# A recommender on one core: the matmuls of two dense layers take both halves of the activations at once, and the second tile's steps move

### What is the reference?

```python
fm = emb_table[jnp.arange(N_CAT)[None, :], cat_idx]          # 26 rows of 128
h = jax.nn.relu(dense_x @ Wd1 + bd1)                         # 13 -> 512
h = jax.nn.relu(h @ Wd2 + bd2)                               # 512 -> 256
dense = jax.nn.relu(h @ Wdf + bdf)                           # 256 -> 128
Z = jnp.concatenate([fm, dense[:, None, :]], axis=1)
S = jnp.einsum('bie,bje->bij', Z, Z)
x = jnp.concatenate([S[:, iu, ju], dense], axis=-1)          # 351 pairs + 128
x = jax.nn.relu(x @ Wt1 + bt1)                               # t1: 479 -> 1024
x = jax.nn.relu(x @ Wt2 + bt2)                               # t2: 1024 -> 1024
x = jax.nn.relu(x @ Wt3 + bt3)                               # t3: 1024 -> 512
x = jax.nn.relu(x @ Wt4 + bt4)                               # t4: 512 -> 256
return jax.nn.sigmoid(x @ Wo + bo)
```

### What does the change do?

In t2 and t3, each block now takes two matmuls: the high weights meet the high and the low activations in one 512-column matmul, whose two results land in the two halves of the accumulator's bank, and the low weights meet the high activations in a 256-column matmul that adds to the first half. ScalarE then copies the second half with the bias added to a new tile `cross`, VectorE adds `cross` to the first half, ScalarE writes the high half of the output from the sum, and VectorE the low half. `NEXT_AT` places the first tile's steps as before, and the second tile's steps, the regroups and the stacks from a start `at` that depends on the part.

```diff
-NEXT_AT = [(6, 8, 9, 10, 11, 12, 14, 14, 15, 16, 17, 18, 19, 19, 20, 21) for _ in PARTS]
-
-NEXT_AT[0] = (9, 10, 12, 13, 14, 15, 16, 16, 17, 18, 18, 19, 20, 20, 21, 22)
+def next_at(number):
+
+    first = (6, 8, 9, 10, 11, 12) if number else (9, 10, 12, 13, 14, 15)
+    at = (16, 14, 15, 15, 16, 16, 17)[number]
+    second = (at, at, at + 1, at + 2, at + 3, at + 4, at + 5, at + 5, at + 6, at + 7)
+    return first + second
+
+
+NEXT_AT = [next_at(number) for number in range(len(PARTS) - 1)]
...
+def merged(step):
+
+    return step[0] == "strip" and step[2] in ("t2", "t3")
...
+        cross = sb("cross", [P, CHUNK])
...
+                    if merged(step):
+                        main = result_at(step, now["acc"])
+                        dve.wait_ge(cross_read, now["merged"] + 1)
+                        nc.vector.tensor_tensor(main, main, cross[:], ALU.add).then_inc(acc_summed, 1)
...
-                    if with_bias(step):
+                    if with_bias(step) or merged(step):
                         nc.vector.scalar_tensor_tensor(parts[1], given, 0.0, parts[0].bitcast(F32),
                                                        ALU.max, ALU.subtract).then_inc(low_y, 1)
...
-                    if with_bias(step):
+                    if merged(step):
+
+                        nc.scalar.activation(cross[:], acc[:, number % ACCS, 1, :], ACT.Identity, bias=b
+                                             ).then_inc(cross_read, 1)
+                        act.wait_ge(acc_summed, now["merged"] + 1)
+                    if with_bias(step) or merged(step):
                         nc.scalar.activation(parts[0], source, ACT.Relu).then_inc(acc_read, 1)
...
+                        last = n == len(blocks) - 1
+                        if merged(step):
+
+                            nc.tensor.matmul(acc[:, now["acc"] % ACCS], strip[:, 0, k, :], given[:, :, k, :],
+                                             start=(n == 0), stop=False)
+                            mm = nc.tensor.matmul(result, strip[:, 1, k, :], given[:, 0, k, :], start=False, stop=last)
+                            continue
```

More of the change, by code:

```diff
@@ L177 @@
 HALVES = {"flip": (range(0, 4), range(4, len(FLIPS))), "regroup": (range(0, 2), range(2, len(REGROUPS)))}
-KINDS = ("spread", "stack", "acc", "split", "piece", "bank", "unit", "tile", "dense", "out")
+KINDS = ("spread", "stack", "acc", "merged", "split", "piece", "bank", "unit", "tile", "dense", "out")
+def merged(step):
+    return step[0] == "strip" and step[2] in ("t2", "t3")
 def counts(step):
@@ L186, in counts @@
     return {"spread": int(kind == "spread"), "stack": int(kind == "stack"),
-            "acc": int(kind == "strip"), "out": int(kind == "out"), "split": int(split),
+            "acc": int(kind == "strip"), "merged": int(merged(step)), "out": int(kind == "out"), "split": int(split),
             "piece": int(kind == "piece"),
@@ L326, in dlrm @@
         unit_zeroed = sem("unit_zeroed")
+        acc_summed = sem("acc_summed")
         wide_h = sem("wide_h")
@@ L340, in dlrm @@
         acc_read = sem("acc_read")
+        cross_read = sem("cross_read")
         out_read = sem("out_read")
@@ L744, in _ @@
                                 result, strip[0:height, a, k, :], given[0:height, b, k, :],
-                                start=(n == 0 and (a, b) == (0, 0)),
-                                stop=(n == len(blocks) - 1 and (a, b) == (1, 0)))
+                                start=(n == 0 and (a, b) == (0, 0)), stop=(last and (a, b) == (1, 0)))
                     mm.then_inc(acc_done, 1)
```

### What does the profiler show before the change?

One profiled execution on the slowest core, in us unless ns is written; L12 is line 12 of the kernel. 1 busy time (PEld: TensorE's weight loads), 2 busy tenths in 40 slices (PEclk: granted clock), 3 DMA queues, 4 the chain that ended last, 5 costly groups with the idle time before them and its releaser, 6 DMA issues.

```text
span 615.0 us, 18176 instructions
## 1 busy us (share of the span) xinstructions
PE 564.8 (92%) x8145; PEld 538.5 (88%) x8145; DVE 214.7 (35%) x493; ACT 239.6 (39%) x507; POOL 396.9 (65%) x421
## 2 busy tenths in 40 slices
PE   0997269989999899999999999999999999999997
PEld 0675269978899899999999999999999999999997
DVE  6764535632341333232333134133413232213111
ACT  1773524543432343243434243244424342424232
POOL 5777777777777777777777777777777777200000
PEclk9999669999999999999999999999999999999999
DMA  6655647995349343754367434933394437400420
GB/s 128 159 115 120 166 80 228 339 341 125 53 71 309 58 54 55 249 134 56 52 161 223 54 54 75 307 55 53 54 283 98 56 53 205 146 3 1 173 102 2
DMA packets 35604, 77.66 MB, mean 126 GB/s; under 512 B 8140, under 2 KB 24028, under 8 KB 30740
## 3 DMA queue, kind: packets, MB, share of 16 engines
q0 software_dynamic: 13312, 27.29, 27.3%
q1 hardware_dynamic: 21496, 49.01, 23.1%
q10 hardware_dynamic: 720, 0.21, 0.2%
HBM read 68.08 MB, written 8.40 MB: 124 GB/s over the span
## 4 chain that ended last, share of the span: by engine, by line
PE 44%; POOL 40%; issue 13%; DMA 1%; ACT 1%; DVE 1%; DVEq 0%
POOL gathered L510 40%; PE acc L743 36%; PE unit L799 3%; PE bank L782 3%; DMA gathered<-table,row_of 1%; PE bank L757 1%; PE unit L813 1%; ACT feats L679 1%; ACT h L650 0%; DVE feats L518 0%; ACT acc L651 0%; DVE feats L517 0%; ACT h L647 0%; DVE h L572 0%; DVE prods L525 0%
## 5 line engine op out<-in xcount | busy, mean ns | idle before, releaser
L510 POOL DMA_INDIRECT gathered<-table,row_of x416 | 396.2, 952 | 129.7 <-issue 126.5
L743 PE MATMUL acc<-h,wt 128*128 128x256 f32 (+1 forms) x2232 | 299.0, 290 | 2.1 <-DVE h L572 1.7
L743 PEld LDWEIGHTS acc<-h,wt 128*128 128x128 f32 x2232 | 277.9, 191 | 8.5 <-DVE h L572 2.5
L650 ACT ACTIVATE h<-acc,bias 128x256 fp32r<-128x256 f32 (+1 forms) x104 | 51.0, 490 | 236.9 <-PE acc L743 236.9
L572 DVE TENSOR_TENSOR h<-acc,h 128x256 fp32r<-128x256 f32 (+1 forms) x104 | 46.2, 445 | 272.5 <-ACT acc L651 257.9
L743 PE MATMUL acc<-x,wt 126*128 126x256 f32 (+2 forms) x768 | 99.0, 287 | 1.4 <-DVE x L557 1.3
L743 PEld LDWEIGHTS acc<-x,wt 126*128 126x128 f32 (+2 forms) x768 | 95.0, 194 | 2.2 <-DVE x L557 1.7
L782 PE MATMUL bank<-eye,gathered 128*128 128x128 f32 x416 | 53.4, 278 | 15.5 <-ACT feats L679 12.4
L782 PEld LDWEIGHTS bank<-eye,gathered 128*128 128x128 f32 x416 | 46.4, 142 | 19.3 <-issue 15.2
L799 PEld LDWEIGHTS unit<-feats 128*27 128x27 f32 x4096 | 43.8, 106 | 19.5 <-issue 8.2
L799 PE MATMUL unit<-feats 128*27 128x26 f32 x4096 | 52.0, 194 | 9.4 <-issue 7.0
(11 more groups left out here) (49 smaller groups left out, 193.4 us busy)
## 6 DMA issues: line engine op xcount, KB each, us to landing
wt<-split_t SPq DMA_DIRECT2D x21, 1024.0 KB, 6.7
raw<-w_t SPq DMA_DIRECT2D x17, 512.0 KB
split_t<-wt SPq DMA_DIRECT2D x8, 1024.0 KB, 10.4
wt_fourth<-split_t SPq DMA_DIRECT2D x8, 1024.0 KB, 6.0
gathered<-table,row_of POOLq DMA_INDIRECT x416, 3.4
raw<-w_d SPq DMA_DIRECT2D x1, 512.0 KB
feats<-xT SPq DMA_DIRECT2D x4, 104.0 KB
rows<-idx SPq DMA_DIRECT2D x1, 208.0 KB, 2.7
```

The lines of the kernel that those rows point to most:

```text
L510: nc.gpsimd.indirect_dma_start(gathered[:, t % SLOTS, c, :], None, table, bass.IndirectOffsetOnAxis(row_of[:, t, c:c + 1], 0)).then_inc(ga ...
L650: nc.scalar.activation(parts[0], source, ACT.Relu, bias=b)
L743: mm = nc.tensor.matmul(result, strip[0:height, a, k, :], given[0:height, b, k, :], start=(n == 0 and (a, b) == (0, 0)), stop=(n == len(bl ...
```

### What were the times without the change?

| what | value |
|---|---|
| time, median of 3 runs | 616.38 us (615.44 to 616.72) |
| span of the profiled execution | 615.0 us |
| TensorE busy | 564.8 us, 92% |
| GpSimd busy | 396.9 us, 65% |
| ScalarE / VectorE busy | 239.6 us, 39% / 214.7 us, 35% |
| gathers: count, from issue to landing (median) | 416, 3.4 us |
| L650 and L651, the two ScalarE reads of a strip, mean | 490 and 456 ns |
| L572, VectorE's low half of a strip, mean | 445 ns |
| L679 and L596, copies of a bank into `feats`, mean | 1082 and 1048 ns |
| chain of waits that ended last, by engine | TensorE 44%, GpSimd 40%, issue 13% |

### What was expected?

The prediction took TensorE and GpSimd's gathers, at nearly the same pace, to bound the kernel. From 616.4 us it took off 10 us for wide matmuls and added 5 us of costs: 611.0 us, range 606.5 to 615.5.

### What happened to the run time?

Run time went up by 2.4%.

The changed kernel takes 630.72 us (median of 4 executions, 628.82 to 632.69), the kernel before in the same comparison 615.91 us. The ratio is 1.0238, with a 95% interval from 1.0211 to 1.0266: the change makes the kernel 2.4% slower. The profiled execution has a span of 630.8 us against 615.0 us.

A forecast was written before the change was run, and what follows sets the result against it.

The forecast's parts named there:

- The bound: Once weights are loaded: TensorE (65.3 us a part) and gathers (65 us) nearly level, so second-tile flips must stand later.
- The gain of the wide matmul: t2 and t3 blocks: 347 ns instead of 360 ns, 13 ns saved each, 1.25 us per part, 10 us in all.
- The evacuation: t2 and t3 strips: fourth hop adds some 0.5 us latency, hidden by two accumulators except at the t3-to-t4 turn.
- the 5 us put down for everything: Whole kernel: longer evacuation and uncovered regroups and stacks together give back some 5 us.
- The rival named in the prediction: ScalarE/VectorE ping-pong with bank copies delays accumulators 0.15 us or more at 96 strips; with stacks 620 us; slower: 0.10.
- The uncovered stacks: Regroups and stacks left behind the last t4 strip: 1 us in parts 0, 4 and 5, 3 us in part 6.
- The sum: Whole kernel: 616.4 - 10 + 5 = 611.0 us, with 0.78 for faster.

The follow-up runs named there:

- short evacuation at the old places: Merged matmuls at the places of the kernel before, with `cross` taken out (high weights with low activations left out of the result): 613.81 us, ratio 0.9956.
- changed kernel with the short evacuation: Changed kernel with `cross`, its read and its addition taken out, t2 and t3 evacuated as before: median of six 630.59 us, ratio 1.0283.

### Why was the prediction wrong?

**What made the kernel slower.** Mainly the later places of the second tile's steps: with the three narrow matmuls kept and only the places changed, the kernel took 627.1 us against 617.15 us, some 10 of the 14.8 us lost. Most of the rest is the evacuation of four hops (ScalarE, VectorE, ScalarE, VectorE), 6.8 us (620.6 us against 613.8 us, both with merged matmuls at the old places), set against a gain from the wide matmuls of 2.5 us (613.8 us against 616.4 us) where nothing else changed. In steps from the kernel before: -2.5 + 6.8 + 10.1 = 14.4 us, the last term being the changed kernel less the merged one at the old places (630.7 - 620.6). These steps follow one another, so they must add up to the whole; the check from outside is that the places cost about 10 us with narrow matmuls too.

**The bound.** The prediction held that TensorE (65.3 us a part) and the gathers (65 us) run at nearly the same pace, so that a gain counts only if the second tile's flips stand later. The two rows given for 65.3 us lie 66.1 us apart, with 0.9 us of gaps in them; part 4 took 65.25 us, so the pace itself holds. The conclusion was not needed for this kernel. In the changed kernel the last gather started at 526.7 us, about as before, but the flips of its tile began at 549.3 us, some 19 us after it could have landed. With merged matmuls and four hops at the old places there was no wait for a gather from part 1 on. The later places guarded against a wait that a slower TensorE no longer met. Without the slowing, with the short evacuation at the old places, the bound may have shown: TensorE waited 3.6 us for gathers in the profiled execution, in parts 0 and 1, where the kernel before waited 2.6 us.

**The gain of the wide matmul.** The prediction had 13 ns a block and 10 us in all, from 227 ns for a wide matmul. This step was mis-sized. The last part, which has no flips and no moved steps, took 49.66 us before and 49.02 us with wide matmuls and the short evacuation: 7 ns a block, 5 us in all if every part gave the same. The whole kernel gave 2.5 us in that comparison, and splitting seven of eight wide matmuls cost 3 to 4 us, or 4 to 6 ns a block. The 227 ns came from one row of 18 matmuls; another stretch of the kernel before, 12 matmuls from 30.30 to 33.12 us, had 235 ns, and with that the sum would have been 5 ns a block and 4 us.

```profile
30.30 2.98 PE L743 MATMUL acc<-wt 128*128 128x512 f32 x12
33.12 4.24 PE L743 MATMUL acc<-h,wt 128*128 128x512 f32 x18
```

The Trainium skill, "TensorE: Matmul & The Clock Gate", section "Back-to-back issue gap", gives 2.5 ns of fixed cost for an isolated matmul, which would make an estimate of 1.9 us for 768 matmuls saved. The measured gain is small as there, but above it, at 2.5 to 5 us.

**The evacuation.** The prediction let two accumulators hide the fourth hop except at turns from t3 to t4. This step failed too: the hop cost 6.8 us, more than the 5 us put down for everything. The time went mostly where ScalarE and VectorE have other work behind it in the same order. With merged matmuls and four hops at the old places, ScalarE's first bank copy of a tile in part 5 began 1.45 us after TensorE began the flips, against 0.93 us in the kernel before, and TensorE's wait for a free bank grew from 0.28 to 0.79 us, in seven parts. The turn to t4 waited 0.33 us where it had not, and 0.83 instead of 0.28 us in the last part. The four hops cost 1.4 us in part 5 (66.2 against 64.8 us), 0.8 us in part 6 and 0.5 us in the last; in part 5, 0.5 and 0.33 us of it are these waits, and the rest was not traced further. The rival named in the prediction, bank copies and hops in one queue, was right in kind, though not by holding back the accumulators at each strip. Its sum was off: 0.15 us at 96 strips is 14.4 us, which on top of the 611 us makes 625 us and not 620.

**The uncovered stacks.** The prediction gave 1 us to each of parts 0, 4 and 5, 3 us to part 6, and nothing to parts 2 and 3. That is 6 us already, more than the 5 us in its sum. The nothing for parts 2 and 3 was put down without a reason, and here the step failed: their regroup moved in front of a t4 strip, half as long as the t3 strip it stood before, and in the changed kernel TensorE waited 1.2 us for the copies into `rows` and 0.7 us for `x`; with only the places changed it waited 0.7 and 0.7 us. That is 1.4 to 1.9 us a turn, twice. The waits at all seven turns of the changed kernel sum to 7.7 us, where the kernel before had 1.4 us, at the first. In part 6 they are 1.60 and 0.62 us. With only the places changed part 6 took 69.0 us against 66.1 us before, as the 3 us said, but in the profiled execution of the changed kernel the clock then stood at half from 576 to 580 us, and the last part took 51.6 us against 49.7 us with only the places changed. Part 6 put back alone brought 4.2 us. The waits do not make up the whole cost of the places: between the profiles of the kernel before and the one with only the places changed they hold 5.3 of 8.7 us, and the rest stays open.

**The sum.** Predicted: -10 and +5. The runs show about -2.5 (up to -5 by the blocks), +6.8 and +10. The direction was missed because the gain was taken at twice its size or more, and the two costs together at less than a third.

### What carries over to other kernels?

When steps are moved in a woven order, look at how long the work is that still stands between each producer and consumer: a strip of 12 matmuls does not cover what one of 24 did, and behind the last strip nothing does. Merging matmuls that stream the same number of columns saved only a few ns each here (4 to 7), which a longer evacuation chain outweighed, since its engines also serve other buffers. Size a small gain from several stretches, and move a guard against a wait only once the wait has been seen.

### What did the runs show of the hardware?

The same waits (1.60 and 0.62 us, 2.40 busy of 4 us) were followed by the lower clock, 0.51, in the profile of the changed kernel, and by 1.00 in the profile of the kernel with only the places changed and in that of the changed kernel with the short evacuation. The latter spread over 13.5 us between executions, with mean granted clocks from 0.964 (632.5 us of span) to 0.977 (619.1 us). Why one execution loses the clock and another does not stays open.
